# Reordering the preparation of a latent-attention kernel, and more filler matmuls in its ramp

**Profiler page.** One profiled execution on the slowest core, in us unless ns is written; L12 is line 12 of the kernel. 1 busy time (PEld: TensorE's weight loads), 2 busy tenths in 40 slices (PEclk: granted clock), 3 DMA queues, 4 the chain that ended last, 5 costly groups with the idle time before them and its releaser, 6 DMA issues. The chain is left out here.

```text
span 497.1 us, 8398 instructions; the slowest of 8 cores (489.2 to 497.1 us)
## 1 busy us (share of the span) xinstructions
PE 447.6 (90%) x2818; PEld 327.4 (66%) x2818; DVE 356.7 (72%) x712; ACT 278.6 (56%) x580; POOL 298.5 (60%) x276
## 2 busy tenths in 40 slices
PE   1688989889999999999999999999988897888896
PEld 1456769666776767766776767766765654774486
DVE  6594885788778877778778778678512269949974
ACT  2365223554673664664755745646524357888964
POOL 1230113967888888887887888888868392004210
PEclk9979975999999999999999999999989899999998
DMA  7950000000000000051000000000000120001000
GB/s 189 190 118 3 1 2 0 2 0 2 1 0 2 1 1 23 1 171 59 5 6 0 7 5 2 7 6 0 7 6 1 55 46 8 1 2 31 23 1 16
DMA packets 14252, 12.46 MB, mean 25 GB/s; under 512 B 4758, under 2 KB 11936, under 8 KB 14148
## 3 DMA queue, kind: packets, MB, share of 16 engines
q1 hardware_dynamic: 13012, 11.35, 9.8%
q10 hardware_dynamic: 1200, 0.59, 0.5%
HBM read 10.38 MB, written 0.20 MB: 21 GB/s over the span
## 5 line engine op out<-in xcount | busy, mean ns | idle before, releaser
L846 POOL TENSOR_TENSOR psum<-psum,pr 128x712 f32<-128x712 f32 (+1 forms) x96 | 142.1, 1481 | 12.2 <-ACT pr L773 1.9
L880 DVE TENSOR_REDUCE mneg<-ps 128x1 f32<-128x768 f32 (+2 forms) x96 | 102.9, 1086 | 38.2 <-PE ps L601 38.1
L773 ACT ACTIVATE pr<-ps 128x712 f32<-128x712 f32 (+2 forms) x128 | 88.8, 694 | 66.2 <-PE ps L619 63.7
L827 POOL TENSOR_TENSOR kLw<-kx,kHw 96x1024 fp32r<-96x1024 f32 x16 | 38.5, 2409 | 30.7 <-ACT kHw L759 23.1
L617 PE MATMUL ps<-qL,kH 96*128 96x356 f32 (+1 forms) x128 | 49.1, 383 | 2.1 <-ACT mT L764 1.0
L635 PE MATMUL ps<-pr,cN 128*32 128x356 f32 (+2 forms) x256 | 48.7, 445 | 0.0
L635 PE MATMUL ps<-pr,V 128*32 128x356 f32 (+2 forms) x256 | 48.7, 445 | 0.0
L617 PEld LDWEIGHTS ps<-qL,kH 96*128 96x128 f32 x128 | 24.6, 193 | 31.8 <-issue 26.6
L619 PE MATMUL ps<-qH,kHw 98*128 98x356 f32 (+1 forms) x128 | 41.2, 322 | 0.0
L619 PE MATMUL ps<-qH,kH 98*128 98x356 f32 (+1 forms) x128 | 41.1, 321 | 0.0
L617 PE MATMUL ps<-qL,kHw 96*128 96x356 f32 (+1 forms) x128 | 41.0, 321 | 0.0
(11 more groups left out here) (292 smaller groups left out, 1155.4 us busy)
## 6 DMA issues: line engine op xcount, KB each, us to landing
wqkv<-in_w_qkv SPq DMA_DIRECT2D x1, 1536.0 KB
f_vO<-f_vN SPq DMA_DIRECT2D x10, 128.0 KB, 2.3
wk<-in_w_wink SPq DMA_DIRECT2D x1, 768.0 KB, 10.7
wselk<-in_w_selk SPq DMA_DIRECT2D x1, 768.0 KB, 6.1
w<-in_w SPq DMA_DIRECT2D x1, 682.0 KB
wq<-in_w_q SPq DMA_DIRECT2D x1, 576.0 KB, 12.7
x<-in_x SPq DMA_DIRECT2D x2, 256.0 KB, 4.8
x<-in_x ACTq DMA_DIRECT2D x2, 256.0 KB, 7.6
```

What stands on the lines that cost most here:

```text
L773: act.activation(pr[(KT * u + i) % NPR][:, :, lo:], pair(k)[:, :, lo:NQ], ACT.Exp).then_inc(free[k], 1)
L827: pool.tensor_tensor(kLw[u % KEYS_AHEAD][:], kx[0:QK, :], kHw[u % KEYS_AHEAD][0:QK, :].bitcast(F32), ALU.subtract).then_inc(S("kLw_done"), 1)
L846: pool.tensor_tensor(psum[u % 2][:, :, lo:], psum[u % 2][:, :, lo:], tile[:, :, lo:], ALU.add).then_inc(S("summed"), 1)
L880: dve.tensor_reduce(mneg[:, QT * a + j:QT * a + j + 1], pair(k)[:, :, 0:w], AX.XY, ALU.max, negate=True).then_inc(free[k], 1)
```

**Timings so far.**

| what | value |
|---|---|
| time, median of 3 runs | 496.74 us (495.66 to 496.95) |
| the profiled execution's own time | 498.87 us |
| its span, slowest core (core 6) | 497.1 us |
| spans of the eight cores | 489.2 to 497.1 us |
| mean granted TensorE clock of core 6 | 0.962 of full speed |
| PE busy | 447.6 us, 90% of the span |
| DVE, ACT, POOL busy | 72%, 56%, 60% |
| first instruction of the attention stage on PE | 38.00 us |

**Task.**

```
y  = layernorm(x)                                  # x: (2, 1024, 128)
nq = rms(y @ w_cq, g_qnorm)                        # query latents, 96 wide
ckv = rms(y @ w_ckv, g_kvnorm)                     # key/value latents, 32 wide
k_rope = rope(y @ w_krope / 16)                    # 64 wide, shared by 16 heads
k1 = [ckv @ w_dk_nope, k_rope];  v1 = ckv @ w_dv
scores = y @ w_imp;  idx = sort(top_k(scores, 32)) # the selection
ks, vs = y[idx] @ w_selk, y[idx] @ w_selv
kw, vw = y @ w_wink, y @ w_winv                    # keys and values from y itself
a1, a2, a3 = attn(q, k1, v1), attn(q, ks, vs), attn(q, kw, vw)
x = x + (g0*a1 + g1*a2 + g2*a3) @ w_proj           # then two more layers
x = x + ffn(layernorm(x))                          # local attention, GELU, twice
```

**Patch.** In the preparation:
- All four chunks of x are loaded through SyncE's queue; the latents' weights `wlat` and the three weights to be transposed (`wqn`, `wdk`, `wdv`) through ScalarE's. TensorE makes the latents before it transposes those weights, and waits for `wlat` alone.
- The values' weights and the keys' weights have semaphores of their own. `wselk` and `wselv` (768 and 256 KB) are loaded in the attention stage.
- Three instead of six value tiles stand ahead of the transpositions of `zk` (EARLY). The last value tile is copied by ScalarE, no longer by VectorE.
- ScalarE makes `yTh` right after `yT`; GpSimd makes `yTl` first, and `wkl` only once `zk` is there.
- VectorE copies the latents out between the statistics of x's later chunks.
- Three instead of eight fillers stand at the end.

In the ramp: fillers of 4, 5 and 8 matmuls before `sel`, `selv` and `selk`.

```diff
-    EARLY = 6
+    EARLY = 3
-PREP_FILLERS = 8
+PREP_FILLERS = 3
@@ sync
-            for c in range(2):
+            for c in range(4):
                 sp.dma_start(x[:, chunk(c), :], x_v[:, chunk(c), :]).then_inc(S(f"x_loaded{c}"), 16)
...
-            for dst, src in first:
-                sp.dma_start(dst, src).then_inc(S("first_loaded"), 16)
+            sp.dma_start(wwinv[:], ins["w_winv"]).then_inc(S("value_weights_loaded"), 16)
+            sp.dma_start(wk[:], ins["w_wink"].rearrange("c h d -> c (h d)")).then_inc(S("key_weights_loaded"), 16)
@@ vector
-            for c in range(2, 4):
-                statistics(c)
+            statistics(2)
...
+            latents_out(0)
+            statistics(3)
+            latents_out(1)
+            normalise(2)
+            for g in range(2, KT // 2):
+                latents_out(g)
...
-                if n:
-                    normalise(2)
...
+            normalise(3)
-            dve.wait_ge(S("v_full"), KT)
-            dve.tensor_copy(V[:, KT - 1, :], ps[:, 7, :]).then_inc(S("last_values"), 1)
@@ gpsimd
-            pool.wait_ge(S("wkh"), 1)
-            pool.tensor_tensor(K["wkl"][:, 0:H * QK], wk[:], K["wkh"][:, 0:H * QK].bitcast(F32), ALU.subtract).then_inc(S("wkl"), 1)
             for c in range(2):
                 keys = slice(BANK * c, BANK * (c + 1))
                 pool.wait_ge(S("yTh"), c + 1)
                 pool.tensor_tensor(K["yTl"][:, keys], yT[:, keys], K["yTh"][:, keys].bitcast(F32), ALU.subtract).then_inc(S("yTl"), 1)
+            pool.wait_ge(S("zk"), 1)
+            pool.wait_ge(S("wkh"), 1)
+            pool.tensor_tensor(K["wkl"][:, 0:H * QK], wk[:], K["wkh"][:, 0:H * QK].bitcast(F32), ALU.subtract).then_inc(S("wkl"), 1)
@@ scalar
-            for c in range(2, 4):
-                act.dma_start(x[:, chunk(c), :], x_v[:, chunk(c), :]).then_inc(S(f"x_loaded{c}"), 16)
+            act.dma_start(wlat[:], ins["w_lat"]).then_inc(S("latent_weights_loaded"), 16)
+            for dst, src in turning:
+                act.dma_start(dst, src).then_inc(S("turning_loaded"), 16)
...
+            for c in range(2):
+                keys = slice(BANK * c, BANK * (c + 1))
+                act.wait_ge(S("yT"), c + 1)
+                act.activation(K["yTh"][:, keys], yT[:, keys], ACT.Copy).then_inc(S("yTh"), 1)
@@ tensor: the latents' matmuls now stand here, ahead of the transposed weights
-            pe.wait_ge(S("small_loaded"), SMALL)
+            pe.wait_ge(S("latent_weights_loaded"), 16)
...
+            pe.wait_ge(S("turning_loaded"), 16 * len(turning))
@@ RAMP
-    ("sel 0", 1), ("mx 0 1 1", 2), ("selv 0", 0), ("mx 0 1 0", 1), ("mx 0 1 2", 0), ("q 1", 2), ("mt 0", 0), ("qh 1",), ("k 1", 0), ("selk 0", 1),
+    ("filler 6 4",), ("sel 0", 1), ("mx 0 1 1", 2), ("filler 7 5",), ("selv 0", 0), ("mx 0 1 0", 1), ("mx 0 1 2", 0), ("q 1", 2), ("mt 0", 0), ("qh 1",), ("k 1", 0), ("filler 8 8",), ("selk 0", 1),
@@ attention, sync
+            sp.dma_start(late["wselv"][:], ins["w_selv"]).then_inc(S("selected_value_weights"), 16)
+            sp.dma_start(late["wselk"][:], ins["w_selk"]).then_inc(S("selected_key_weights"), 16)
```

More of the change, by code:

```diff
@@ L136, in prepare @@
         w_proj = ins["w_proj"]
-        small = [(wlat[:], ins["w_lat"]), (cosn[:], ins["cos_keys"]), (cols[:], ins["cols"]), (kx1[QK:, :], ins["key_rows"]),
-                 (causal[:], ins["causal"]), (wqn[:], ins["w_dq_nope"]), (wdk[:], ins["w_dk_nope"]), (wdv[:], ins["w_dv"])]
-        first = [(wwinv[:], ins["w_winv"]), (wk[:], ins["w_wink"].rearrange("c h d -> c (h d)"))]
+        turning = [(wqn[:], ins["w_dq_nope"]), (wdk[:], ins["w_dk_nope"]), (wdv[:], ins["w_dv"])]
+        small = [(cosn[:], ins["cos_keys"]), (cols[:], ins["cols"]), (kx1[QK:, :], ins["key_rows"]), (causal[:], ins["causal"])]
         weights = [
@@ L145, in prepare @@
             (wp[32:64, :, :], w_proj.rearrange("(h d) c -> d h c", d=VD)), (wp[96:128, :, :], w_proj.rearrange("(h d) c -> d h c", d=VD)),
-            (late["iota"][:], ins["iota"]), (late["cs2"][:], ins["cos_ranks"]), (late["wselk"][:], ins["w_selk"]), (late["wselv"][:], ins["w_selv"]),
+            (late["iota"][:], ins["iota"]), (late["cs2"][:], ins["cos_ranks"]),
         ]
@@ L192, in _, with latents_out @@
                 normalise(c)
-            for c in range(2, 4):
-                statistics(c)
+            statistics(2)
+            def latents_out(g):
+                dve.wait_ge(S("lat_full"), g + 1)
+                dve.tensor_copy(z[:, 2 * g:2 * g + 2, :], ps[:, 2 + g, :].rearrange("p (e n) -> p e n", e=2)[:, :, QL:QL + LAT]).then_inc(S("lat_copied"), 1)
+            latents_out(0)
[4 more added lines that the diff above has]
+                latents_out(g)
+            for j in range(QT):
+                t = KT - QT + j
+                dve.tensor_copy(zq[:, j, :], ps[:, 2 + t // 2, BANK // 2 * (t % 2):BANK // 2 * (t % 2) + QL]).then_inc(S("latq_copied"), 1)
             dve.wait_ge(S("small_loaded"), SMALL)
@@ L199, in _ @@
             dve.tensor_copy(K["identr"][:], ident[:]).then_inc(S("masks"), 1)
[L201 to L206, removed]
             dve.wait_ge(S("squares"), 1)
@@ L235, in _ @@
                     dve.tensor_copy(dst[rows, :, rows], ps[rows, 6, P * n:P * (n + 1)].rearrange("p (g d) -> p g d", g=QUADS)).then_inc(S("diag"), 1)
-            normalise(3)
             for c in range(2):
@@ L297, in _ @@
                 act.activation(yT[:, BANK * g:BANK * (g + 1)], ps[:, g, :], ACT.Copy).then_inc(S("yT"), 1)
[L298 to L303, removed]
+            root_of_variance(2)
+            for c in range(2):
+                keys = slice(BANK * c, BANK * (c + 1))
+                act.wait_ge(S("yT"), c + 1)
+                act.activation(K["yTh"][:, keys], yT[:, keys], ACT.Copy).then_inc(S("yTh"), 1)
+            root_of_variance(3)
             act.wait_ge(S("lat_copied"), KT // 2)
@@ L307, in _ @@
             act.activation(sqq[:], zq[:], ACT.Square).then_inc(S("squares"), 1)
-            values_out(0)
+            act.wait_ge(S("weightsT"), 1)
+            act.activation(wqnT[:].rearrange("p g l -> p (g l)"), ps[:, 7, 0:QUADS * QL], ACT.Copy).then_inc(S("wqnT"), 1)
             act.wait_ge(S("msq"), 2)
             inverse_root(msq[:], ln_msq[:], rrms[:], "rrms", 0)
-            for c in range(2):
-                keys = slice(BANK * c, BANK * (c + 1))
-                act.activation(K["yTh"][:, keys], yT[:, keys], ACT.Copy).then_inc(S("yTh"), 1)
+            values_out(0)
+            act.wait_ge(S("key_weights_loaded"), 16)
+            act.activation(K["wkh"][:, 0:H * QK], wk[:], ACT.Copy).then_inc(S("wkh"), 1)
             for t in range(1, EARLY):
@@ L328, in _ @@
             act.activation(wq[:, :, QK:], ps[0:QL, 2, :].rearrange("l (h j) -> l h j", j=KVL), ACT.Copy).then_inc(S("wq"), 1)
-            for t in range(EARLY, KT - 1):
+            for t in range(EARLY, KT):
                 values_out(t)
@@ L356, in _ @@
                     mm.then_inc(S("lat_full"), 1)
+            pe.wait_ge(S("turning_loaded"), 16 * len(turning))
+            for n, w in enumerate((wdk, wdv)):
+                for g in range(QUADS):
+                    pe.transpose(ps[:, 6, P * n + KVL * g:P * n + KVL * (g + 1)], w[:, P * g:P * (g + 1)], ident[0:KVL, 0:KVL])
+            for g in range(QUADS):
+                mm = pe.transpose(ps[:, 7, QL * g:QL * (g + 1)], wqn[:, P * g:P * (g + 1)], ident[0:QL, 0:QL])
+            mm.then_inc(S("weightsT"), 1)
             def values(t):
                 if t == 0:
-                    pe.wait_ge(S("first_loaded"), 16 * len(first))
+                    pe.wait_ge(S("value_weights_loaded"), 16)
                     pe.wait_ge(S("wqnT"), 1)
@@ L688, in _ @@
                     wait_read(pe, "sel", 0)
+                    pe.wait_ge(S("selected_value_weights"), 16)
                     for g in range(QUADS):
@@ L693, in _ @@
                     wait_read(pe, "sel", 0)
+                    pe.wait_ge(S("selected_key_weights"), 16)
                     for h in range(H):
```

**Forecast.** The prediction took the preparation to lie wholly on the path to the end, with TensorE busy throughout after the ramp. It summed 496.7 - 8 (preparation) - 1.5 (ramp fillers) to about 487.3 us, range 483 to 492.

**Outcome.** New time over old: 0.9936, so faster.

The kernel after takes 493.50 us (median), the kernel before 496.74 us: the ratio is 0.9936, with a 95% interval of 0.9917 to 0.9956. That is faster by 3.2 us (by 2.2 us at the interval's weak end), and well short of the 9.4 us that was forecast. One of the five executions of either kernel, in which the cores of one die (four of the eight) ran at a lower clock and took over 520 us, is left out of the ratio.

What follows compares the result with a forecast made beforehand.

Steps and rivals of the forecast that it cites:

- the attention stage starts at 38 us, and will start at 30: 8 us less: Preparation: all of it lies on the path, so the attention stage's start on TensorE moves from 38.0 to 30 us.
- ScalarE's stretch of keys, query latents and five value tiles: End of the new preparation: ScalarE is the longest there, about 8 us from 21 us on.
- the way to a slower kernel: Half clock when attention begins, and staying: preparation gains only 3 us, fillers add 4 or more; about 499 us, slower 0.04.
- The change takes all four off the chain: Preparation: load wait 2.74 us, msq 2.38, six value passes 5.49, last load at 33.3 us all stop holding it.
- GpSimd's wkl beside VectorE's msq: Preparation: the 8-element msq operation takes 2.38 us on VectorE while GpSimd makes wkl, and holds the chain.
- The ramp fillers bring 1.5 us net: Ramp: fillers cost time but bring full clock back sooner, worth 5 to 7 us; net about 1.5 us less.

**Why the prediction was wrong.**

The forecast was 487.3 us, 9.4 us less; measured were 493.5 us, 3.2 us less. The direction and the place were right. (The forecast's own terms, 8 and 1.5 us, add up to 487.2.)

**The main cause of the measured outcome is the shorter preparation.** The attention stage begins 4.0 us earlier on the median core (31.1 instead of 35.1 us). With the new preparation but without the three groups of ramp fillers the kernel took 492.14 us, ratio 0.9924 (0.9897 to 0.9951). With those fillers alone in the kernel before, it took 497.15 us beside 496.95, ratio 1.0009 (0.9986 to 1.0032). Which of the parts of the new preparation brings how much is shown only for two of them, below; the latents' place, VectorE's new order, the later loads and the fewer fillers at the end were not taken out one by one.

**The step that failed: "the attention stage starts at 38 us, and will start at 30: 8 us less".** It was wrong at both ends, more so at the first.
- The 38.0 us were those of the slowest core alone (core 6). TensorE was at half clock there for 6.8 us (granted clock 0.50 from 26 to 32 us), VectorE's 8-element operation msq took 2.38 us, and zk, the input of the keys' transpositions, was there at 29.4 us. The other seven cores began the attention stage at 34.4 to 36.0 us, with msq at 1.13 us on core 1. Three of the eight microseconds did not exist on the median core. The profile page shows one core, and its spans (489.2 to 497.1 us) said that this core was 6 us off the median.
- The median core after begins at 31.1 us, not 30. ScalarE's stretch of keys, query latents and five value tiles was forecast at 8 us from 21 us on; it took 7.65 us, but began at 23.1 us. Two things made it late: zk was ready at 21.4 us and not near 20, and its transpositions began 1.2 us behind it on the median core, because TensorE was at half clock for 3.4 us while it made the value tiles ahead of them. Seven of the eight cores had this. On the eighth, at full clock, the attention stage came 8.9 us behind zk instead of 10.0. A half clock in a shorter preparation was named in the forecast, as the way to a slower kernel; it came, but cost 1.1 us, and was over before the attention stage began.

Those two ends are 2.9 and 1.1 us; with the 1.5 us of the ramp fillers (below) they are 5.5 of the 6.2 us that are missing. The rest is inside the interval of the measured gain (2.2 to 4.1 us).

**"The change takes all four off the chain" was half right.** The four were the latents' wait for the last small load, msq beside GpSimd's subtraction, six value tiles ahead of zk's transpositions, and the last load. Against the kernel before, zk came 6.3 us earlier on the median core (27.7 to 21.4 us): the latents' matmuls begin 4.6 us earlier (15.5 to 10.9 us), ahead of the small weights, and no GpSimd subtraction stands beside VectorE's operations on the way from them to zk. The other two were not on the chain of the median core. The last load landed at 33.3 us on core 6, 4.7 us ahead of the attention stage. And the six value tiles ahead of zk's transpositions held them only on the two cores with half clock there (2.1 us on core 6); on the other six they began 0.06 us behind zk. With six again ahead in the new preparation, the transpositions began 3.5 us later and the attention stage only 0.3 us later (31.4 us). The tiles cost about the same on either side of the keys: with the last three of them left out the stage began 6.1 us behind the start of the transpositions instead of 8.7, and the kernel took 490.17 us. So 2.6 of the 6.3 us were given back between zk and the attention stage: 1.1 by the half clock, 1.5 by the new order behind zk, where ScalarE and TensorE take turns on five value tiles (from 26.6 to 30.7 us).

**"GpSimd's wkl beside VectorE's msq" was right as a mechanism and worth little alone.** With only that part of the change (the split of the keys' input early, GpSimd's long subtraction wkl once zk is there), zk came 3.4 us earlier and the attention stage 1.3 us, and the time was 496.52 us, ratio 0.9990 (0.9963 to 1.0017). The transpositions of zk then waited 1.1 us for the value tiles, the same subtraction met VectorE's normalisations (3.28 us instead of 1.11), and VectorE's old order ended the stage.

**"The ramp fillers bring 1.5 us net" did not reach the slowest core.** The clock did what was forecast: half clock between 40 and 90 us fell from 15.8 to 3.8 us a core, and the selected keys' matmuls took 2.83 us instead of 5.21. Counted from the start of the attention stage, the fillers brought head 1 forward by 1.0 us in the kernel before and by 0.9 us in the kernel after (means of the eight cores of one execution). Over the executions that the ratios use, the mean span of the eight cores fell by 1.1 us with them in the kernel before (491.8 to 490.7 us) and not at all in the kernel after (488.1 without, 488.0 with). The slowest core, which is the metric, gained 0.2 us in the kernel before, no more than noise. In the profiled execution what was won was lost again at 355 to 368 us, where five cores instead of two fell to half clock. Why they did is open.

The Trainium skill, "TensorE: Matmul & The Clock Gate", section Terms, puts the penalty of a throttled clock at the throttled time times one less the ratio of the clocks, which is 0.5 us for each microsecond at half clock. Between heads 12 and 15 the traces show a little less: 1.5 us for 3.4 us, and 2.9 us for 6.8 us. In the ramp, 12 us less at half clock brought about 1 us, with about 4.5 us of fillers (17 of them, at 2.14 us for eight) paid for it. An estimate by that section, 6 us less those 4.5, would have been 1.5 us.

**What to carry to other kernels.**

Before a stage is priced, look at the same milestone on all cores: if the page's core is an outlier, its extra waits are not the kernel's, and removing them doesn't move the others. When work is moved from ahead of a chain to behind it, ask what ends the stage once the chain is short; here the chain to zk lost 6.3 us and the stage 4.0, because the moved tiles then formed the end and TensorE was at half clock ahead of the transpositions. A filler is to be judged at the end of the kernel, and on the core that the metric counts, not by the clock it restores: here 12 us less at half clock brought 1 us at head 1 and nothing that the time shows.

**What the runs showed of the hardware.**

- The eight cores run one program, but fall to half clock at different places and for different times (3.4 to 23.9 us in all between 40 and 90 us, in one execution of the kernel before). What makes one fall and another not, these traces don't settle: ahead of the value tiles in the kernel after, TensorE sat idle for 2.09 us on core 1, which fell to 0.50, and for 2.97 us on core 2, which stayed at 1.00; and a stretch in which it was busy 2.45 of 4 us was followed by a granted clock of 0.50 on one core and of 1.00 on another. The same page of the Trainium skill, in "What's actually happening", says of the number of slow matmuls at a kernel's start that it is "run-variable"; the traces show the like later in a kernel, from core to core within one execution.
- A VectorE operation that starts beside a GpSimd subtraction can be held until that subtraction is over. In the kernel before the 8-element msq operation took 0.32 to 2.38 us, by core, and on every core it ended 0.02 to 0.04 us behind GpSimd's 3.44 us subtraction; with none beside it, it took 0.17 us. A 128x256 product took 1.48 us instead of 0.42 and ended 0.28 us behind the 1.3 us subtraction that it met; the first of four normalisations took 2.25 us instead of 0.34. So the cost is what is left of the subtraction, and not a factor. Other VectorE work beside the same subtractions kept its length: the two reductions of squares (0.42 and 0.45 us) and the copies out of PSUM (1.23 us for four).
- The Trainium skill, "GPSIMD Engine Reference", section 1 Specifications, says that GpSimd shares its SBUF interfaces with VectorE, and names VectorE instructions with two SBUF inputs or in a two-port mode as those that contend. The traces agree for the two-input products; msq and the normalisations have one tensor as input, and no trace here shows which mode they ran in.
- Moved to another place, that subtraction holds up whatever VectorE does there (a 96x512 kL1 subtraction took 1.91 us beside it, 0.69 us without).
